# Two chunks and four weight pieces loaded during the last head pairs, the row maximum turned by TensorE, the last store awaited later

## What was changed

Chunks 0 and 1 of the turned rows and weight pieces 0 to 3 of the gate projection are loaded into the region of the query weights `wq`, in steps N to N + 4 of the attention; before, it was chunk 0 alone. The weight buffer `wg` holds the other eight pieces, loaded at the start of the projection behind the three raw pieces of `Meanwhile` (before: behind four of the weight pieces). The maximum over the partitions is made by a transpose on TensorE and a reduction on VectorE, in place of GpSimd's all-reduce. The buffer `xt` and its semaphores now outlive the attention, and the wait for the last stores of turned rows stands behind the issue of the weight loads.

```diff
 IMG = S - TEXT
+EARLY_W = 4
...
+        xt = early.enter_context(nc.sbuf_tensor("at_xt", [P, 2, KD, P], F32, side="right"))
+        attend_pairs(nc, a, x_in, xn_d, k_d, v_d, x1, xt_d, wg_d, wq, wo, xt, ahead, big, scal, ident, neghalf)
...
-        xt = ph.sb("xt", [P, 2, KD, P])
...
-        xt_stored = [ph.sem(f"xt_stored{i}") for i in range(2)]
...
                     if s == N:
                         sp.wait_ge(q_full, N)
                         for i in range(2):
-                            sp.wait_ge(xt_stored[i], 16 * NB * NTE // 2)
-                        sp.dma_start(wq[:, 0, 0:KD * CT].bitcast(F32), xt_d[0]).then_inc(first_x, 16)
+                            sp.wait_ge(xt_stored[i], 16 * NB * NTE)
+                        for c in range(2):
+                            sp.dma_start(wq[:, 0, c * KD * CT:(c + 1) * KD * CT].bitcast(F32), xt_d[c]).then_inc(first_x, 16)
+                    if N < s <= N + EARLY_W:
+                        j = s - N - 1
+                        sp.dma_start(wq[:, 1, j * 2 * KD * P:(j + 1) * 2 * KD * P].bitcast(F32), wg_d[j].bitcast(F32)).then_inc(first_w, 16)
                 for i in range(NY):
                     sp.wait_ge(stored[i], 16 * len(range(i, B, NY)))
-                for i in range(2):
-                    sp.wait_ge(xt_stored[i], 16 * (B * NTE // 2))
...
-                pool.wait_ge(row_max, 1)
-                pool.partition_all_reduce(big[:, 0:1], mx_row[:], P, RMAX).then_inc(all_max, 1)
...
                 dve.wait_ge(mx_done, NTE * B)
                 dve.tensor_reduce(mx_row[:], mx[:], AX_X, ALU.max).then_inc(row_max, 1)
                 dve.wait_ge(all_max, 1)
-                scale_of(dve, Count(dve, settled), scal, big[:, 0:1], S_X, I_X, None, None)
+                c = Count(dve, settled)
+                c.done(dve.tensor_reduce(big[:, 0:1], qb[:, 0:P], AX_X, ALU.max))
+                c.wait()
+                scale_of(dve, c, scal, big[:, 0:1], S_X, I_X, None, None)
...
+                pe.wait_ge(q_done, N)
+                pe.wait_ge(row_max, 1)
+                pe.transpose(qb[:, 0:P], mx_row[:].broadcast_to([P, P]), ident[:]).then_inc(all_max, 1)
...
-                    wg = low.sb("wg", [P, KF, 2, KD, P], F32R)
-                    project(nc, "pg", xq, lambda part, k, j: wg[:, j, part, k, :], raw_gate, big, S_G, I_G, scal, chunk, turned=xt_d, xf=wq[:, :, 0:KD * CT].bitcast(F32), first_x=first_x, fetch=(wg, wg_d), meanwhile=lambda ph: Meanwhile(
+                    wg = low.sb("wg", [P, KF - EARLY_W, 2, KD, P], F32R)
+                    wg_first = wq[:, 1].rearrange("p (j a k n) -> p j a k n", j=EARLY_W, a=2, k=KD)
+                    project(nc, "pg", xq, lambda part, k, j: wg_first[:, j, part, k, :] if j < EARLY_W else wg[:, j - EARLY_W, part, k, :], raw_gate, big, S_G, I_G, scal, chunk, turned=xt_d, xf=wq[:, 0].rearrange("p (a n) -> p a n", a=2).bitcast(F32), ahead=ahead, fetch=(wg, wg_d), meanwhile=lambda ph: Meanwhile(
...
                 if turned is not None:
-                    sp.wait_ge(first_x, 16)
-                    sp.sem_inc(xi_ready[0], 16)
-                for j in range(len(fetched)):
-                    sp.dma_start(fetch[0][:, j].rearrange("p a k n -> p (a k n)").bitcast(F32), fetch[1][j].bitcast(F32)).then_inc(fetched[j], 16)
-                    if side and j == KF // 4:
-                        side.prefill(sp)
+                    sp.wait_ge(first_x, 32)
+                    for i in range(2):
+                        sp.sem_inc(xi_ready[i], 16)
+                if side:
+                    side.prefill(sp)
+                for j in range(EARLY_W, len(fetched)):
+                    sp.dma_start(fetch[0][:, j - EARLY_W].rearrange("p a k n -> p (a k n)").bitcast(F32), fetch[1][j].bitcast(F32)).then_inc(fetched[j], 16)
+                for sem in xt_late:
+                    sp.wait_ge(sem, 16 * (B * (S // P) // 2))
...
                 def body(c, par, first, last, half):
-                    if not last:
+                    if not last and not (first and turned is not None):
                         load_rows(c + 1, 1 - par)
...
                 def high_first():
-                    act.wait_ge(first_x, 16)
+                    act.wait_ge(first_x, 32)
                     act.wait_ge(xq_stored[0], 16)
...
                         pe.wait_ge(r_copied, KF * c + j + 1)
-                        if fetch and first:
+                        if fetch and first and j == 0:
+                            pe.wait_ge(first_w, 16 * EARLY_W)
+                        if fetch and first and j >= EARLY_W:
                             pe.wait_ge(fetched[j], 16)
```

More of the change, by code:

```diff
@@ L142, in kernel_program @@
         big = top.enter_context(nc.sbuf_tensor("big", [P, 4], F32))
-        first_x = top.enter_context(nc.semaphore("first_x"))
+        first_x, first_w, xt_late = top.enter_context(nc.semaphore("first_x")), top.enter_context(nc.semaphore("first_w")), [
+            top.enter_context(nc.semaphore(f"xt_late{i}")) for i in range(2)]
         with ExitStack() as early:
             wq = early.enter_context(nc.sbuf_tensor("xo_Wq", [P, 2, KD * INNER], F32R, side="right"))
-            cross_attention(nc, a, x_in, ctx_in, x1, xt_d, wg_d, wq, first_x, big, scal, ident, neghalf)
-            quantized_ffn(nc, a, ctx_in, x1, xt_d, wg_d, wq, first_x, early, x2, raw_up, raw_gate, keys_d, bias_d, big, scal, ident, neghalf)
+            cross_attention(nc, a, x_in, ctx_in, x1, xt_d, wg_d, wq, early, (first_x, first_w, xt_late), big, scal, ident, neghalf)
+            quantized_ffn(nc, a, ctx_in, x1, xt_d, wg_d, wq, (first_x, first_w, xt_late), early, x2, raw_up, raw_gate, keys_d, bias_d, big, scal, ident, neghalf)
         with Phase(nc, "lo", leaf=False) as ph:
@@ L232, in jobs_of_block, with cross_attention @@
     return [("k", m) for m in range(NPAIR)] + [("v", t, h) for t in range(len(block.tiles)) for h in range(2)]
-def cross_attention(nc, a, x_in, ctx_in, x1, xt_d, wg_d, wq, first_x, big, scal, ident, neghalf):
+def cross_attention(nc, a, x_in, ctx_in, x1, xt_d, wg_d, wq, early, ahead, big, scal, ident, neghalf):
     xn_d = nc.dram_tensor("xn_parts", (B, P, 2, KD, S), F32R).ap()
@@ L241, in cross_attention @@
         project_context(nc, a, x_in, ctx_in, xn_d, k_d, v_d, wg_d, wq, wo, ident, neghalf)
-        attend_pairs(nc, a, x_in, xn_d, k_d, v_d, x1, xt_d, wq, wo, first_x, big, scal, ident, neghalf)
+        xt = early.enter_context(nc.sbuf_tensor("at_xt", [P, 2, KD, P], F32, side="right"))
+        attend_pairs(nc, a, x_in, xn_d, k_d, v_d, x1, xt_d, wg_d, wq, wo, xt, ahead, big, scal, ident, neghalf)
 def project_context(nc, a, x_in, ctx_in, xn_d, k_d, v_d, wg_d, first, second, ident, neghalf):
@@ L587, in _, with attend_pairs @@
                         turn(n)
-def attend_pairs(nc, a, x_in, xn_d, k_d, v_d, x1, xt_d, wq, wo, first_x, big, scal, ident, neghalf):
+def attend_pairs(nc, a, x_in, xn_d, k_d, v_d, x1, xt_d, wg_d, wq, wo, xt, ahead, big, scal, ident, neghalf):
+    first_x, first_w, xt_stored = ahead
     SEG = [(0, TEXT), (TEXT, S)]
@@ L1197, in scalar_step, with quantized_ffn @@
             act.activation(self.place(par, half, m, 0), self.turned[m][:], ACT.Copy).then_inc(self.hi_done, 1)
-def quantized_ffn(nc, a, ctx_in, x1, xt_d, wg_d, wq, first_x, before, x2, raw_up, raw_gate, keys_d, bias_d, big, scal, ident, neghalf):
+def quantized_ffn(nc, a, ctx_in, x1, xt_d, wg_d, wq, ahead, before, x2, raw_up, raw_gate, keys_d, bias_d, big, scal, ident, neghalf):
     xq = nc.dram_tensor("xq", (NCH, P, KD * CT), I16).ap()
@@ L1246, in scale_of, with project @@
     c.wait()
-def project(nc, name, xq, w, raw, big, scale, inverse, scal, chunk, raw_gate=None, gate=None, sq_d=None, turned=None, xf=None, first_x=None, fetch=None, meanwhile=None):
+def project(nc, name, xq, w, raw, big, scale, inverse, scal, chunk, raw_gate=None, gate=None, sq_d=None, turned=None, xf=None, ahead=None, fetch=None, meanwhile=None):
     NBANK = 4
@@ L1255, in project @@
     LAG = 1
+    first_x, first_w, xt_late = ahead if ahead else (None, None, [])
     with Phase(nc, name) as ph:
```

## The computation

```python
def act_qdq(x):                                  # quantize and dequantize, with one scale for the whole tensor
    qmax = 2.0 ** (ACT_BITS - 1) - 1.0
    scale = jnp.maximum(jnp.max(jnp.abs(x)) / qmax, 1e-12)
    return jnp.clip(jnp.round(x / scale), -qmax - 1.0, qmax) * scale
...
x = x + _L0_xattn_ref(_layernorm(x), ctx_1024, ...)     # 16 x 256 rows of 512, 16 heads of 64
# _L0_ffn_ref(_layernorm(x), ...):
x = act_qdq(x)
up = act_qdq(x @ lpbq_dequant(w_up).T)
gate = act_qdq(x @ lpbq_dequant(w_gate).T)               # 512 -> 1536
...
```

## The kernel as it stood

| | |
|---|---|
| time before, median of 3 (lowest to highest) | 3362.61 us (3362.14 to 3363.12) |
| profiled execution, own time / span | 3366.48 us / 3364.4 us |
| TensorE busy (share of the span) | 3144.0 us (93%) |
| VectorE / ScalarE / GpSimd busy | 1965.9 / 1665.2 / 792.3 us |
| mean granted TensorE clock, as a share of full speed | 0.971 |
| last store of x1 rows (line 711), issue to landing, min/median/max of 16 | 2.7 / 3.2 / 4.2 us |
| load of a 1 MB chunk before the stage's end (line 742), issue to landing | 5.3 us |
| loads of weight pieces (line 1328), issue to landing, min/median/max of 12 | 3.2 / 8.1 / 14.1 us |
| DMA share and rate, 1230 to 1240 us | 0.23, 79 GB/s |
| DMA share and rate, 1240 to 1250 us | 0.89, 326 GB/s |
| DMA share and rate, 1250 to 1260 us | 1.00, 389 GB/s |

### Profiler output for the unedited kernel

One profiled execution on the slowest core, in us unless ns is written; L12 is line 12 of the kernel. 1 busy time (PEld: TensorE's weight loads), 2 busy tenths in 40 slices (PEclk: granted clock), 3 DMA queues, 4 the chain that ended last, 5 costly groups with the idle time before them and its releaser, 6 DMA issues. The chain is left out here.

```text
span 3364.4 us, 51211 instructions
## 1 busy us (share of the span) xinstructions
PE 3144.0 (93%) x16792; PEld 2687.5 (80%) x16792; DVE 1965.9 (58%) x3425; ACT 1665.2 (49%) x3210; POOL 792.3 (24%) x882
## 2 busy tenths in 40 slices
PE   7999979999999979999996798996979999999998
PEld 6988969999999957887874576885857888888886
DVE  3245549999999965557888995554843222222211
ACT  3132249999999953336676786564722111111110
POOL 0000038888888830000000200003700000000000
PEclk9999989999999999999998898998989999999999
DMA  6487755555555545556666676444831110001000
GB/s 187 120 250 228 228 171 165 172 177 173 171 167 173 158 154 195 180 172 204 225 217 220 215 261 224 156 162 158 265 116 60 38 38 27 24 26 38 32 26 13
DMA packets 370165, 503.46 MB, mean 150 GB/s; under 512 B 58940, under 2 KB 237420, under 8 KB 366032
## 3 DMA queue, kind: packets, MB, share of 16 engines
q1 hardware_dynamic: 356458, 473.37, 45.0%
q0 software_dynamic: 4768, 18.88, 1.6%
q10 hardware_dynamic: 8720, 8.41, 0.7%
HBM read 292.86 MB, written 174.11 MB: 139 GB/s over the span
## 5 line engine op out<-in xcount | busy, mean ns | idle before, releaser
L2625 DVE SCALAR_TENSOR_TENSOR lf_hT<-lf_hb,lf_hT 128x512 fp32r<-128x512 f32 x128 | 88.5, 691 | 571.0 <-ACT lf_hT L2701 571.0
L2701 ACT ACTIVATE lf_hT<-lf_hb 128x512 fp32r<-128x512 f32 x128 | 76.6, 598 | 669.1 <-PE lf_py L195 639.6
L775 POOL TENSOR_TENSOR at_prob<-at_prob,at_rec 128x308 f32<-128x308 f32 (+1 forms) x256 | 261.3, 1043 | 85.5 <-DVE at_rec L815 85.2
L915 ACT ACTIVATE at_prob<-at_sc,at_nm 128x77 f32<-128x77 f32 (+1 forms) x1024 | 277.8, 386 | 6.9 <-DVE at_nm L802 4.5
L193 PE MATMUL lf_hb<-lf_xT,lf_w 128*128 128x512 f32 x512 | 204.8, 400 | 1.3 <-DVE lf_hT L2625 1.3
L195 PE MATMUL lf_hb<-lf_xT,lf_w 128*128 128x512 f32 x512 | 203.7, 398 | 0.0
L195 PE MATMUL lf_py<-lf_w,lf_hT 128*128 128x512 f32 x512 | 203.7, 398 | 0.0
L193 PE MATMUL lf_py<-lf_w,lf_hT 128*128 128x512 f32 x512 | 203.4, 397 | 0.0
L194 PE MATMUL lf_hb<-lf_xT,lf_w 128*128 128x512 f32 x512 | 203.3, 397 | 0.0
L194 PE MATMUL lf_py<-lf_w,lf_hT 128*128 128x512 f32 x512 | 203.2, 397 | 0.0
L808 DVE TENSOR_REDUCE at_sums<-at_prob 128x4 f32<-128x308 f32 (+1 forms) x256 | 166.1, 676 | 17.3 <-ACT at_prob L915 17.1
(11 more groups left out here) (338 smaller groups left out, 9218.0 us busy)
## 6 DMA issues: line engine op xcount, KB each, us to landing
at_kr<-k_rows SPq DMA_DIRECT2D x256, 128.0 KB, 3.0
at_qs<-at_qst SPq DMA_DIRECT2D x512, 64.0 KB, 2.0
raw_gate<-pg_stage SPq DMA_DIRECT2D x96, 256.0 KB, 2.0
pu_rg<-raw_gate SPq DMA_DIRECT2D x96, 256.0 KB, 3.3
raw_up<-pu_stage SPq DMA_DIRECT2D x96, 256.0 KB, 2.4
om_raw<-raw_up SPq DMA_DIRECT2D x48, 512.0 KB, 4.5
dn_raw<-raw_up SPq DMA_DIRECT2D x48, 512.0 KB, 3.8
xn_parts<-pr_xturned SPq DMA_DIRECT2D x32, 512.0 KB, 5.0
```

Of the source, the lines that this page charges most:

```text
L775: ins = pool.tensor_tensor(prob[:, i, :, lo:hi], prob[:, i, :, lo:hi], rec[:, z, g, :].unsqueeze(2).broadcast_to([P, 2 * NTE, hi - lo]), A ...
L915: ins = act.activation(prob[:, i, m, lo:hi], sc[n % 2][:, m, lo:hi], ACT.Exp, bias=nm[:, n % 2, g, m:m + 1])
L2625: dve.scalar_tensor_tensor(hT[:, i, 1, :], hb[i][:], 0.0, hT[:, i, 0, :].bitcast(F32), ALU.max, ALU.subtract).then_inc(h_done, 1)
L2701: act.activation(hT[:, m % 2, 0, :], hb[m % 2][:], ACT.Relu).then_inc(h_hi, 1)
```

## Measured

The edit hardly moved the run time (-0.21%).

The changed kernel takes 3355.15 us (median of 15, 3351.59 to 3357.80) against 3363.11 us of the kernel before (median of 15, 3357.84 to 3367.26). The medians differ by 8.0 us. The estimated ratio of the two times is 0.9979, with a 95% interval of 0.9971 to 0.9986: about 7.1 us less, between 4.7 and 9.8. The forecast was 9.3 us less, which lies inside this interval.

A forecast was written before the change was run, and what follows sets the result against it. TensorE was taken to bound the gate projection, so only its idle stretches could give time: 3.4 + 4.1 + 1.8 = 9.3 us, from 3362.6 to 3353.3 us, with a range of 3349.0 to 3359.5 us.

The forecast's parts named there:

- First step: the turn of stages: From attention to gate projection: the last x1 store's landing would end the stage, TensorE starting near 1240.1 us; 3.4 us saved.
- The slow 4 us at the projection's start: Start of the gate projection: this slow stretch would stay, with no gain counted.
- Second and third step: the waits in chunk 0: Gate projection: TensorE's two waits for dequantized pieces, the longer 3.5 us, would both go; 4.1 us saved.
- the slow clock behind them: After the long wait, mean granted clock 0.89 over 16 us: 3.5 us at 1.2 GHz, half lost; 1.8 us saved.
- a jam of transfers: Reading of the waits: a result store behind 6 MB of weights and a 1 MB chunk held ScalarE 7.9 us, VectorE behind.
- Later stages keep their order: After the three touched stretches: later stages keep their order; the sum held no cost for them.
- The tail of the attention: End of the attention: extra transfers meet little traffic (DMA share 0.23 before the turn) and should cost nothing.
- The way to the other side: Early 4 MB delay tail stores, VectorE waits on weights: 9 us and 4 more lost, about 3367 us; slower had chance 0.04.

## Looking back

### Why the prediction was right in its direction and somewhat too large

The main cause of the 7.1 us (interval 4.7 to 9.8; 9.3 were forecast, so the times alone do not show that the forecast was too large) is that 3 MB of transfers (a chunk and four weight pieces) no longer stand in the queue when the gate projection begins. The sizes of the parts are read from the traces. With the early loads and their order alone, the stretch from the issue of the attention's last x1 store to the end of the projection is 5.7 us shorter. The second cause is the shorter turn of stages, 3.7 us alone. In the changed kernel the gain had reached 9.7 us at the end of chunk 0 (52.1 to 42.4 us from the same store), and fell to 7.8 us at the end of the projection, because a third thing, not forecast, took 1.8 us back. It is more than the 1.5 us by which the 7.8 us of the traces fall short of the forecast, since the turn of stages gave 0.5 us more than forecast.

*First step: the turn of stages, 3.4 us.* It measured 3.9 us: from the store's issue to the first product it took 9.73 us before and 5.85 us after. The reason given was right: the maximum was ready early, the landing of the last x1 store ended the stage (SyncE's last wait was 0.4 us for it), and TensorE then waited for the first low part. The forecast put ScalarE's start 4.2 us behind the store's issue, and it came after 3.6 us. The slow 4 us at the projection's start stayed, as forecast.

*Second and third step: the waits in chunk 0, 4.1 us, and the slow clock behind them, 1.8 us.* Together 5.9 us; chunk 0 went from 42.35 to 36.58 us, 5.8 us less. TensorE had no wait for a dequantized piece left, and the granted clock from 1266 to 1282 us rose from 0.89 to 1.00. The reading as a jam of transfers holds: in the kernel before the DMA share from 1250 to 1260 us was 1.00 at 389 GB/s, and ScalarE stood 7.9 us for a store of results. That wait ended 32.8 us after the issue of the last x1 store, and 26.8 us after it with the early loads and their order alone. The Trainium skill (SBUF — State Buffer, "SBUF: two separate sides") puts the peak of transfers between SBUF, the on-chip memory, and HBM at about 436 GB/s on the side of SBUF; the trace comes near it with 389 GB/s. The forecast named the order of the raw pieces beside the early loads: with the order alone chunk 0 was 5.3 us shorter but began 4.1 us later, a net 1.3 us (rounded terms), and ScalarE's wait for the store ended 33.1 us after the x1 store, no sooner than before; so nearly all of the gain needs the early loads.

*The step that failed: "Later stages keep their order", from which the sum took no cost for the rest of the projection.* The order did stay, but the products with the four early weight pieces (0 to 3 of 12), which now lie in the region of the query weights, did not keep their pace. Each starts 233.3 ns after the one before it, in place of 226.7 ns, in all eight chunks: 6.6 ns x 48 products x 7 chunks is 2.2 us, and the starts show chunks 1 to 7 longer by 1.8 us, because the turned pieces beside piece 2 hide a part. The cause is the start address of the weights. The region of the query weights begins 32 bytes past a multiple of 64 (byte 196,576 of a partition), the old buffer at a multiple of 256. With a pad that puts the region at a multiple of 256, and another that takes the second buffer 32 bytes off, the two paces swapped, 227 and 233.5 ns; with 32 bytes of pad (a multiple of 64, not of 128) it was 229.0 ns, and the stretch from the store's issue to the end of the projection was 9.2 us shorter than before (3.9 us at the turn, 5.9 us in chunk 0, less 0.5 us in chunks 1 to 7), close to the 9.3 us forecast. The Trainium skill (SBUF — State Buffer, "Operand start alignment") asks of an operand's start a multiple of its element size, as a question of legality and not of speed; all places tried here satisfy that for four bytes, and the pace differs all the same.

*The tail of the attention.* The early transfers cost nothing there: in the profiled execution of the changed kernel TensorE's last output product of the attention came 0.8 us later than before (1230.0 and 1229.2 us), but its first query product had already come 0.7 us later (457.2 and 456.5 us).

*The way to the other side,* a hold-up of the tail's stores with a new wait of VectorE on loads, did not come about: the wait of VectorE for a raw piece, 3.0 us before, is gone from the changed kernel.

What stays open. In the profiled pair the whole is 8.4 us shorter and the projection's end 7.0 us earlier on the clock of the span; the other 1.4 us lie in later stages which the change does not touch, and executions of one kernel differ by as much. The timed runs of the single parts (0.9991 with an interval of 0.9979 to 1.0002 for the turn of stages, 0.9996 with 0.9985 to 1.0008 for the loads) are too wide to rank the parts or to confirm their sizes, and the second ends at 5.0 us less, below the 5.7 us of the trace. The sizes rest on one trace of each kernel. Early loads with the old order of the raw pieces were not tried. The alignment of the weights is shown as the cause in this projection, and two places that were not changed agree: the next projection reads weights from byte 17,152, a multiple of 256, and its products start 226.8 ns apart, while weights at byte 101,344, 32 past a multiple of 64, go with 233.3 ns. It is no full rule. The attention's output products, also 512 columns wide, have both operands at multiples of 256 and start 231.5 ns apart. Its products of 256 columns with weights in the query region start 116.9 ns apart at 32 past a multiple of 64 and 119.3 ns apart at a multiple of 256. What sets these apart was not tried.

### What to carry to other kernels

When a phase begins with a burst of loads, look for who stands behind the burst: here a result store waited for weights, ScalarE for the store, VectorE behind ScalarE, and TensorE behind VectorE, and then the clock fell. Loads moved into a quiet stretch paid at every link of that chain, while a new order alone mostly moved the wait. When data moves into a reused buffer, compare the distance of starts of the instructions that read it, old place against new: 3% on a third of the products of one stage is hard to see in busy shares, and here ate 1.8 of 9.7 us.

### What the hardware showed that was not expected

- In the gate projection the start address of TensorE's weights changed the pace of its products: 226.7 ns at a multiple of 256 bytes, 229.0 ns at a multiple of 64 that is none of 128, 233.3 to 233.5 ns at a multiple of 32 that is none of 64 (products of 512 columns at a granted clock of 1.00). The fast and the slow pace were seen both low and high in the partition (bytes 107,264 and 196,352; 107,296 and 196,576), the 229.0 ns at byte 196,544 alone.
- For products of 256 columns in the attention, with weights in the same region, the order was the reverse: a mean of 116.9, 117.8 and 119.3 ns between starts at bytes 196,576, 196,544 and 196,352.
- The duration of the weight load did not change with the address, 188 ns in every case of the gate projection. The Trainium skill (TensorE: Matmul & The Clock Gate, "Step-by-step: what each phase is for") says that the load of the next weights has a read port of its own and takes no bandwidth from the running product; the durations of the loads agree, the distance of the products does not stay the same.
- The first all-reduce over partitions on GpSimd began 3.7 us after its input was ready (1234.66 to 1238.40), the next one, at the end of the gate projection, 0.1 us after it (1526.68 to 1526.79). The trace has GpSimd's MODIFY_POOL_CONFIG of the first one at 1232.4 us, and 6.0 us of idle time between it and the reduction; in two other traces this idle time is 5.8 and 5.6 us. The 3.7 us may be what was left of that time when the input came; no run tests it.
